# GAT layer after a graph convolution: n of the last two tiles by a dot product on VectorE, first-half leaky relus inside the loop, GpSimd's work released by events

### What does this kernel compute?

```
def reference(x, adj, L0_gnn_W, L0_gnn_b, L1_gnn_W, L1_gnn_a):
    # x [8, 1024, 256]; adj [1024, 1024] int32, symmetric, with the diagonal; W0 [256, 512]; W1 [256, 128]; a [2, 128, 1]
    h = maximum(layernorm(x), 0)
    mi, mj = h @ Wi.T, h @ Wj.T                    # Wi, Wj: halves of W0
    x = x + deg * (mi + b) + adj @ mj              # deg: the row's count of neighbours
    X = maximum(layernorm(x), 0)
    h = X @ W1
    e = leaky_relu(h @ a[0] + transpose(h @ a[1]), 0.2)      # e[i, j] = s[i] + n[j]
    alpha = softmax(e - 1e9 * (1 - adj), axis=-1)
    return x + concatenate([alpha @ h, h], axis=-1)
```

### What does the change do?

The two columns n of row tiles 6 and 7 are no longer taken from hh. TensorE spreads the column W1 a[1] of wa as a row, ScalarE copies it to SBUF (wa_row), VectorE multiplies the centred and rectified tile with it, sums along the row, and scales the sum by rstd; TensorE spreads that column. The relu of xn now lies in VectorE's centring. The spreads of tiles 0 to 3 move into the middle of the loop's last neighbour sum, and the first-half leaky relus of row tiles 0 and 1 into the loop's last pass on ScalarE; row tile 1 is in two halves as well. The copy of hh of tile 7 moves behind the first exponentials. The row extreme of the second half of row tile 0 starts from that of the first, so the small reduce between them goes. GpSimd makes masks 2, 3 and 4 after given events of the loop and masks 5, 6 and 7 after given scores; its adds of h to x wait for later scores, two at a time; VectorE makes no mask. The rows of the adjacency are loaded in another order, and the filler matmuls ahead of attention go from 11 to 6.

```diff
@@ -19,10 +19,11 @@
 O_BANKS = 2
 ROW_BUFFERS = 4
 COUNTED = 2
-ROWS_IN = (6, 7, 4, 3, 0, 5, 1, 2)
+DIRECT = 2
+ROWS_IN = (6, 7, 0, 1, 2, 3, 4, 5)
 ACT_MASKS = {4: 0, 5: 1}
-POOL_MASKS = {1: 4, 2: 6, 3: 7, 4: 5, 7: 2}
-DVE_MASKS = {3: 3}
+LOOP_MASKS = {4: 2, 5: 3, 6: 4}
+LATE_MASKS = {2: 5, 3: 6, 4: 7}
 X_LOADS = [(0, 1), (2, 3), (4, 5, 6, 7)]
 POOL_CENTERS = (4, 5, 6, 7)
 PAIRS = 4
...
@@ -44,6 +45,8 @@
 
     halves = [slice(0, N // 2), slice(N // 2, N)]
     COUNTED_FROM = T - COUNTED
+    DIRECT_FROM = T - DIRECT
+    EARLY = T // 2
 
     widths = [len(X_LOADS[0]) * D] + K * [2 * D] + [len(X_LOADS[1]) * D, len(X_LOADS[2]) * D, SMALL, P]
     starts = [P * sum(widths[:n]) for n in range(len(widths))]
...
@@ -85,8 +88,12 @@
         mi_b = sb("mi_b", [P, T, D])
         agg = sb("agg", [P, 2, D])
         hh = sb("hh", [P, T, HC])
+        wa_row = sb("wa_row", [P, D])
+        dot_products = sb("dot_products", [P, DIRECT, D])
+        dot = sb("dot", [P, DIRECT])
+        n_column = sb("n_column", [P, DIRECT])
         neg_max = sb("neg_max", [P, T])
-        neg_max_part = sb("neg_max_part", [P, 2])
+        neg_max_part = sb("neg_max_part", [P, 1])
         deg = sb("deg", [P, COUNTED])
         den = sb("den", [P, T])
         den_half = sb("den_half", [P, 2])
...
@@ -261,13 +271,25 @@
 
 
             for t in range(T):
+                if t in LOOP_MASKS:
+                    if t < COUNTED_FROM:
+                        pool.wait_ge(x1_ready, t + 1)
+                    else:
+                        pool.wait_ge(xn_ready[1], t)
+                    pool.sem_inc(pool_passed)
+                    make_mask(LOOP_MASKS[t])
                 pool.wait_ge(moments_ready[1], t + 1)
                 pool.sem_inc(pool_passed)
                 inverse_deviation(1, slice(t, t + 1), t + 1)
-                if t in POOL_MASKS:
-                    make_mask(POOL_MASKS[t])
+
+            for scored, t in LATE_MASKS.items():
+                pool.wait_ge(scores_ready, scored)
+                pool.sem_inc(pool_passed)
+                make_mask(t)
 
             for t in range(T):
+                if t % 2 == 0:
+                    pool.wait_ge(scores_ready, 5 + t // 2)
                 add_hh(t)
 
         @block.scalar
...
@@ -320,7 +342,7 @@
                 act.wait_ge(t_done[1], t + 1)
                 act.activation(h2T[:, :, P * t:P * t + P],
                                t_bank[t % 2][:, 0:K * P].rearrange("p (k c) -> p k c", k=K),
-                               ACT.Relu).then_inc(h2_ready, 1)
+                               ACT.Copy).then_inc(h2_ready, 1)
 
             def hh_copy(t):
                 act.wait_ge(rstd_ready[1], t + 1)
...
@@ -328,10 +350,16 @@
                 act.activation(hh[:, t, :], hh_bank[t % 2][:, 0:HC], ACT.Copy,
                                scale=rstd[:, 1, t:t + 1]).then_inc(hh_ready, 1)
 
+            def spread_wa():
+                act.wait_ge(wa_spread, 1)
+                act.copy(wa_row[:], n_bc[:, N // 2:N // 2 + D]).then_inc(wa_row_ready, 1)
+
             def leaky(t, cols=slice(0, N)):
 
-                act.wait_ge(n_spread, T if cols.stop == N else T // 2)
+                act.wait_ge(n_spread, EARLY if cols.stop == N // 2 else T)
                 act.wait_ge(hh_ready, t + 1)
+                if t < COUNTED:
+                    act.wait_ge(deg_ready, t + 1)
                 if t >= ROW_BUFFERS:
                     act.wait_ge(pt_done, 2 * (t - ROW_BUFFERS + 1))
                 act.activation(row[t % ROW_BUFFERS][:, cols], n_bc[:, cols], ACT.Prelu, bias=hh[:, t, S_COL:S_COL + 1],
...
@@ -351,6 +379,9 @@
             for t in range(T):
                 if t + 2 < T:
                     adj_columns(t + 2)
+                if t == T - 1:
+                    leaky(0, halves[0])
+                    leaky(1, halves[0])
                 if t >= 2:
                     hi2(t - 2)
                 if t >= 3:
...
@@ -358,16 +389,16 @@
                 if t == 2:
                     for late in range(COUNTED_FROM, T):
                         count_neighbours(late)
+                if t == 4:
+                    spread_wa()
                 if t in ACT_MASKS:
                     make_mask(ACT_MASKS[t])
             hi2(T - 2)
             hh_copy(T - 3)
-            leaky(0, halves[0])
             hh_copy(T - 2)
             hi2(T - 1)
-            hh_copy(T - 1)
             leaky(0, halves[1])
-            leaky(1)
+            leaky(1, halves[1])
 
             def exponent(t):
                 scores = row[t % ROW_BUFFERS]
...
@@ -391,6 +422,8 @@
                 exponent(t)
                 if t - 1 in ACT_HALVES:
                     copy_pT_half(t - 1)
+                if t == 0:
+                    hh_copy(T - 1)
                 if t < T - 2:
                     leaky(t + 2)
             copy_pT_half(T - 1)
...
@@ -426,8 +459,26 @@
 
             def center2(t):
                 dve.wait_ge(moments_ready[1], t + 1)
-                dve.tensor_scalar(xn[:, t, :], xs[:, t, :], moments[:, 1, t, 0:1], None,
-                                  ALU.subtract).then_inc(xn_ready[1], 1)
+                dve.tensor_scalar(xn[:, t, :], xs[:, t, :], moments[:, 1, t, 0:1], 0.0, ALU.subtract,
+                                  ALU.max).then_inc(xn_ready[1], 1)
+
+            def dot_n(t):
+
+                n = t - DIRECT_FROM
+                dve.wait_ge(xn_ready[1], t + 1)
+                dve.wait_ge(wa_row_ready, 1)
+                dve.sem_inc(dve_passed)
+                dve.tensor_tensor_reduce(dot_products[:, n, :], xn[:, t, :], wa_row[:], 1.0, 0.0, ALU.mult, ALU.add,
+                                         dot[:, n:n + 1]).then_inc(dot_ready, 1)
+
+            def scale_n(t):
+
+                n = t - DIRECT_FROM
+                dve.wait_ge(dot_ready, n + 1)
+                dve.wait_ge(rstd_ready[1], t + 1)
+                dve.sem_inc(dve_passed)
+                dve.tensor_tensor(n_column[:, n:n + 1], dot[:, n:n + 1], rstd[:, 1, t:t + 1],
+                                  ALU.mult).then_inc(n_column_ready, 1)
 
             def mj_rest(t):
                 dve.wait_ge(rstd_ready[0], t // 2 + 1)
...
@@ -508,11 +559,6 @@
                 bn(1, t)
                 aggregate_bn(1, t)
 
-            def make_mask(t):
-
-                dve.wait_ge(adj_loaded[t], 16)
-                dve.tensor_scalar(mask[t], mask_raw[:, t, :], -NEG, NEG, ALU.mult, ALU.add).then_inc(mask_dve, 1)
-
             for t in range(COUNTED_FROM):
                 first_layer(t)
                 stats2(t)
...
@@ -521,37 +567,42 @@
                 center2(t)
                 if t < K:
                     attention_sums(t)
-                if t in DVE_MASKS:
-                    make_mask(DVE_MASKS[t])
             for t in range(COUNTED_FROM, T):
                 add_neighbours(t)
                 stats2(t)
                 center2(t)
+                dot_n(t)
+            for t in range(DIRECT_FROM, T):
+                scale_n(t)
 
             def mask_ready(t):
                 if t in ACT_MASKS.values():
                     dve.wait_ge(mask_act, list(ACT_MASKS.values()).index(t) + 1)
-                elif t in DVE_MASKS.values():
-                    dve.wait_ge(mask_dve, list(DVE_MASKS.values()).index(t) + 1)
                 else:
-                    dve.wait_ge(mask_pool, list(POOL_MASKS.values()).index(t) + 1)
-
-            def score_rows(t, cols, lowest):
+                    order = [*LOOP_MASKS.values(), *LATE_MASKS.values()]
+                    dve.wait_ge(mask_pool, order.index(t) + 1)
+
+            def score_rows(t, cols, start, lowest):
 
                 buffer = row[t % ROW_BUFFERS][:, cols]
-                return dve.tensor_tensor_reduce(buffer, buffer, mask[t][:, cols], -1.0, FAR, ALU.add, ALU.min, lowest)
+                return dve.tensor_tensor_reduce(buffer, buffer, mask[t][:, cols], -1.0, start, ALU.add, ALU.min, lowest)
 
             def first_scores(half):
-                dve.wait_ge(leaky_ready, half + 1)
-                mask_ready(0)
-                dve.sem_inc(dve_passed)
-                score_rows(0, halves[half], neg_max_part[:, half:half + 1]).then_inc(part_scores, 1)
+                dve.wait_ge(leaky_ready, 2 * half + 1)
+                if half == 0:
+                    mask_ready(0)
+                    dve.sem_inc(dve_passed)
+                    score_rows(0, halves[0], FAR, neg_max_part[:]).then_inc(part_scores, 1)
+                else:
+                    dve.wait_ge(part_scores, 1)
+                    dve.sem_inc(dve_passed)
+                    score_rows(0, halves[1], neg_max_part[:], neg_max[:, 0:1]).then_inc(scores_ready, 1)
 
             def scores(t):
-                dve.wait_ge(leaky_ready, t + 2)
+                dve.wait_ge(leaky_ready, t + 3)
                 mask_ready(t)
                 dve.sem_inc(dve_passed)
-                score_rows(t, slice(0, N), neg_max[:, t:t + 1]).then_inc(scores_ready, 1)
```

(50 more changed lines are left out.)

### Where does the old version spend its time?

The page is one execution under the profiler, slowest core; times in us unless marked ns, Lnnn a source line. Parts: engine busy times, 40 slices in busy tenths (PEclk is TensorE's granted clock), DMA queues, the critical chain, the costliest instruction groups (busy, mean ns, idle before and its releaser), DMA issues.

```text
span 74.9 us, 1397 instructions; the slowest of 8 cores (72.9 to 74.9 us)
## 1 busy us (share of the span) xinstructions
PE 66.9 (89%) x465; PEld 56.1 (75%) x465; DVE 52.6 (70%) x132; ACT 48.4 (65%) x87; POOL 31.3 (42%) x55
## 2 busy tenths in 40 slices
PE   3995799798999999999999787968999999999960
PEld 1333488465889999999999664446899999999950
DVE  1009889853435699999999945699689999994410
ACT  3404517295999915999781593899999898863000
POOL 1003315999999043399993479990000000000000
DMA  0799999999999999998400000000000030210431
GB/s 0 124 361 234 282 278 280 341 269 337 339 308 332 324 321 352 332 306 256 190 22 0 4 0 0 0 0 0 0 9 0 8 132 0 93 47 0 140 114 35
DMA packets 4183, 11.56 MB, mean 154 GB/s; under 512 B 464, under 2 KB 976, under 8 KB 4176
## 3 DMA queue, kind: packets, MB, share of 16 engines
q1 hardware_dynamic: 4032, 11.41, 49.1%
q10 hardware_dynamic: 144, 0.07, 0.3%
HBM read 10.42 MB, written 1.05 MB: 153 GB/s over the span
## 4 chain that ended last, share of the span: by engine, by line
PE 63%; ACT 12%; DMA 6%; issue 6%; DVE 5%; POOL 4%; DVEq 0%; ACTq 0%; POOLq 0%
PE single L761 17%; PE single L670 10%; PE single L671 10%; PE pair L606 10%; DMA xs<-in_front 6%; PE pair L601 6%; POOL xn L239 4%; ACT adj_t_raw L380 3%; ACT adj_t_raw L337 3%; ACT hh L328 2%; DVE stats L403 2%; PE single L601 2%; PE single L651 2%; PE single L641 2%; ACT hT_hi L282 1%
## 5 line engine op out<-in xcount | busy, mean ns | idle before, releaser
L670 PE MATMUL single<-mj_hi,adjT 128*128 128x258 f32 (+1 forms) x64 | 16.1, 291 | 0.0
L761 PE MATMUL single<-hh,adj_t_raw 128*128 128x128 f32 x128 | 15.7, 276 | 0.1
L671 PE MATMUL single<-mj_lo,adjT 128*128 128x256 f32 x64 | 15.6, 282 | 0.0
L761 PEld LDWEIGHTS single<-hh,adj_t_raw 128*128 128x128 f32 x128 | 14.9, 192 | 0.3 <-DVE adj_t_raw L563 0.3
L542 DVE CUSTOM_DVE_ANT_0 adj_t_raw<-adj_t_raw,mask_raw 128x1024 f32<-128x1024 f32 (+1 forms) x9 | 11.0, 1226 | 2.5 <-ACT adj_t_raw L337 2.5
L670 PEld LDWEIGHTS single<-mj_hi,adjT 128*128 128x128 f32 x64 | 12.1, 189 | 0.2
L671 PEld LDWEIGHTS single<-mj_lo,adjT 128*128 128x128 f32 x64 | 12.1, 188 | 0.0
L218 POOL TENSOR_SCALAR rstd<-moments 128x1 f32<-128x1 f32 (+1 forms) x12 | 3.4, 284 | 15.4 <-DVE moments L407 15.0
L403 DVE BATCH_NORM_STATS2 stats<-xs 128x6 f32<-128x256 f32 x16 | 6.5, 422 | 4.6 <-DMA xs<-in_front 4.4
L606 PE MATMUL pair<-ident,adj_t_raw 128*128 128x128 f32 x64 | 8.7, 276 | 1.0 <-ACT adj_t_raw L377 0.5
L337 ACT ACTIVATE adj_t_raw<-n_bc,hh 128x1024 f32<-128x1024 f32 (+1 forms) x9 | 9.0, 1014 | 0.4 <-PE n_bc L693 0.4
(11 more groups left out here) (69 smaller groups left out, 108.1 us busy)
## 6 DMA issues: line engine op xcount, KB each, us to landing
adj_t_raw<-in_adj_t SPq DMA_DIRECT2D x8, 512.0 KB, 14.0
mask_raw<-in_adj SPq DMA_DIRECT2D x8, 512.0 KB, 20.2
out<-xs SPq DMA_DIRECT2D x3, 256.0 KB, 2.4
xs<-in_front SPq DMA_DIRECT2D x2, 256.0 KB, 5.2
wl_raw<-in_front SPq DMA_DIRECT2D x2, 256.0 KB, 4.7
xs<-in_front SPq DMA_DIRECT2D x1, 512.0 KB, 7.0
small<-in_front SPq DMA_DIRECT2D x1, 384.0 KB, 8.0
out<-xs SPq DMA_DIRECT2D x1, 128.0 KB, 2.0
```

Of the source, the lines that this page charges most:

```text
L670: nc.tensor.matmul(bank[:, 0:width], w, mj_hi[:, j, 0:width], start=j == 0, stop=False)
L671: ins = nc.tensor.matmul(bank[:, 0:D], w, mj_lo[:, j, :], start=False, stop=j == T - 1)
L761: ins = nc.tensor.matmul(o_bank[t % O_BANKS][:, 0:H], pT[t % 2][:, j, :], hh[:, j, 0:H], start=j == 0, stop=j == T - 1)
```

### What were the times without the change?

| | us |
|---|---|
| median of 3 runs (76.41 to 76.79) | 76.77 |
| the profiled execution's own time | 77.06 |
| its span, slowest core | 74.9 |
| spans of the eight cores | 72.9 to 74.9 |
| busy: TensorE matmuls | 66.9 |
| busy: VectorE | 52.6 |
| busy: ScalarE | 48.4 |
| busy: GpSimd | 31.3 |

### What did the forecast say?

TensorE's gapless attention was taken to set the end, started by a fixed chain behind row tile 0's second leaky relu. Minus 1.7, minus 0.5, minus 0.2 and plus 0.3 summed to minus 2.1 us: 74.6 us, range 73.9 to 75.7.

### What happened to the run time?

Run time went down by 2.4%.

The changed kernel takes 74.81 us (median of 4 runs, 74.72 to 74.83), the kernel before 76.75 (76.41 to 76.79) beside it. The ratio is 0.9761 with a 95% interval of 0.9724 to 0.9798: 1.94 us faster, against the 2.1 forecast. The ratios of the experiments leave out three executions that ran much longer than the others of their kernel: one of the 19 of the kernel before (77.3 us) and two of the ten of experiment two (79.7 and 81.6 us).

The account below looks back on a forecast made before the run.

Parts of the forecast that it names:

- plus 0.3: Attention's start: the copy of hh of tile 7 now lies between first exponentials and next relu, adding 0.3 us.
- The end is set by TensorE's steady attention, behind a fixed chain: Attention: TensorE works without a gap, 2.66 us a row tile, started by a fixed ScalarE chain after row tile 0's second relu.
- GpSimd's late masks and adds: Attention: deferred masks and adds fall beside reads of PSUM, so TensorE's stretch keeps its length.
- n of the last tiles by a dot product, minus 1.7 us: Last add to second leaky relu: about 2.7 us instead of 4.4, as n leaves the route through hh.
- The 0.15 us for the scaling: Between dot product or power and relu: scaling n takes 0.15 us, followed by a spread of 0.35.
- The add earlier by 0.5 us: Loop's end: with masks elsewhere VectorE's last add waits for TensorE alone and starts at 41.75 instead of 42.24.
- Loop longer by 0.6 us: Neighbour loop: TensorE's last product comes some 0.6 us later, for four spreads and two transposes of wa inside it.
- First scores without GpSimd beside them, minus 0.2 us: Attention's start: the first scores no longer meet GpSimd's work, saving 0.2 us.
- A fall of the granted clock as the strongest way to slower: Attention: fewer fillers and a gap drop the clock to 1.2 GHz, doubling two row tiles: 79.9 us; chance of slower 0.06.

Follow-up runs that it names:

- experiment two: The changed kernel with GpSimd's schedule and row load order of before, dot product and early leaky relus kept; 76.31 us, ratio 0.9957 to the kernel before.

### Why was the prediction right on the time, and which steps missed?

The kernel fell from 76.75 to 74.81 us, forecast 74.6. The mechanisms held, but one was read as belonging to every core, and it belongs to the late one. By stages, from the last core of before to that of the changed kernel, the four terms of the forecast (minus 1.7, minus 0.5, minus 0.2, plus 0.3) measured minus 1.47, minus 0.42, minus 0.33 and plus 0.26, so the errors partly cancelled.

- **The main cause.** About half of the gain is the shorter route of n (net of what the change added to the loop and to attention), half the end of a lateness that two of eight cores had in the profiled execution and that set the slowest. With the dot product taken out and the clock kept up by 11 filler matmuls, the kernel took 75.66 us (ratio to the kernel before 0.9918, where the whole change has 0.9761) and each core needed 49.5 us from the first neighbour product to the end, against 48.4 to 48.5 with it. With GpSimd's new schedule alone, the kernel before fell from 76.65 to 75.64 us (ratio 0.9882), and no core was late.
- **The end is set by TensorE's steady attention, behind a fixed chain: held.** A row tile costs 0.87 + 1.79 us before and after. From the first exponential to the end the cores need 24.29 us before and 24.55 after, and the difference is the copy of hh that the change put there (0.26; 0.3 was forecast). GpSimd's late masks and adds cost nothing in that stretch: with them alone, in the kernel before, it took 24.3 us too.
- **n of the last tiles by a dot product, minus 1.7 us: held, mis-sized.** From the last add to the leaky relu it is 4.37 us before and 2.90 after, so minus 1.47. The power ended 2.17 us after the add, as forecast. Scaling and spread with their hand-overs took 0.73, not 0.50. The 0.15 us for the scaling stood on no row of the trace before; the two scalings took 0.42.
- **The add earlier by 0.5 us: held on the core that was read, with a cause that was only half named.** It moved from 42.24 to 41.63 us, of which 0.19 is that the later core began its loop earlier; the change made 0.42. The prediction blamed VectorE's mask and one add of 1.29 us that met GpSimd's mask. Those are on every core, where they cost little: an ordinary core's last add still started only 0.59 us after the last neighbour product; the schedule brought it to 0.46. What made it 1.48 on the slowest core was GpSimd's first mask, which waited 1.25 us for its load of the adjacency and, with the next mask, then fell on VectorE's add and centring (0.75 and 1.15 us instead of 0.42 and 0.37). Moving the first four masks one tile later, in one line, brought the kernel before to 75.83 us from 76.65. The late load is not the only way to it: in the changed kernel with GpSimd's old schedule, a core whose first mask waited for nothing was late as well (50.1 us from first neighbour product to end), since the mask began together with an add, which took 1.27 us.
- **Loop longer by 0.6 us: held** (18.23 to 18.83 us). The prediction counted it as the price of the change as a whole. In truth 0.4 of it, the four early spreads, bought nothing: with spreads and first-half relus back behind the loop the kernel took 74.32 us beside 76.40 of the kernel before (ratio 0.9717, interval 0.9689 to 0.9745; with them 0.9761, interval 0.9724 to 0.9798). These two were not run side by side and their intervals overlap, so the times alone do not show it. The traces do: without the early spreads every core needed 47.99 to 48.07 us from the first neighbour product to the end, with them 48.43 to 48.48, and on the slowest cores the loop is 0.4 shorter and every later stage the same to 0.01. One part of the change is a loss.
- **First scores without GpSimd beside them, minus 0.2 us: held, but the term was short.** From relu to exponential it went from 2.02 to 1.69 us, minus 0.33. With GpSimd's new schedule alone it was 1.83, so GpSimd's part is 0.19, as forecast. The sum forgot the small reduce between the halves, which the change also removes; it fits the other 0.14, but no run undid it alone.
- **A fall of the granted clock as the strongest way to slower: did not happen, but stood close.** Over its runs the changed kernel showed a mean clock of 0.998 on two cores and 1.00 on the others. Without the dot product and with the same 6 fillers, a lower mean clock (0.974 to 0.977) stood on 19 of 80 spans of cores, in the trace a fall to 0.50 for some 3 us, and the time was 76.35 us; with 11 fillers it was 75.66, on another chip, and no core of 40 fell. On the first chip the one execution without a fall took 75.60. With the dot product and GpSimd's old schedule a single core of 64 fell. The fall cost the core 1.0 us (25.30 against 24.29 from the first exponential to the end), not the 5.3 that the prediction gave it.
- **The parts do not add.** With the dot product and the early relus but GpSimd's old schedule the kernel took 76.31 us (ratio 0.9957), and its cores that were not late needed as long as an ordinary core of the kernel before (49.4 to 49.5 us). Its last mask, 1.04 us long, met the scaling of n, whose two instructions took 1.14 us instead of 0.42. The dot product moves work onto VectorE at just the time when GpSimd made a mask, so it needs the new schedule.

The blocking follows a rule of the Trainium skill, the page "SBUF — State Buffer", section "SBUF: two separate sides": VectorE and GpSimd share one port pair under an exclusive lock, which VectorE also wants when an operation has two SBUF inputs or runs in a mode that uses both ports. The traces agree: adds and scalings with two SBUF inputs grew beside a mask (0.42 to 1.29, 0.42 to 1.14 us). Centrings, which read one tensor from SBUF, grew too (0.37 to 1.15); whether they run in such a mode no run here shows.

### What carries over to other kernels?

Where the metric is the slowest of several cores, compare its stages with an ordinary core's before costing a change: 0.95 us of 50.4 was a lateness that two of eight cores had, and moving four of GpSimd's masks by one tile took most of it away (49.5 us on every core). Work off the critical path on an engine that runs in order should not hang on the arrival of a load when a neighbour's work can be held up by it. Here it was released by an event after which VectorE had little that a mask would hold up, and all eight cores then needed the same from the first neighbour product to the end, within 0.05 us. Early work pays only if the engine that does it is short of time later: the early relus filled time that ScalarE had anyway, and their four spreads went into TensorE's full loop.

### What did the runs show of the hardware?

- Five filler matmuls made the difference for the clock, as far as two chips can be compared. Ahead of the first transposes of attention TensorE was idle for 1.31 us behind 5 recorded fillers on the core that fell; after it had taken up work again, during the products behind those transposes, its granted clock went to 0.50 of full speed. Another core of the same execution had the same gap and kept 1.00. With 11 fillers (and 0.23 us of idle time), on another chip, no core of 40 fell, against 19 of 80. The Trainium skill's page "TensorE: Matmul & The Clock Gate", section "What's actually happening", says that the gate depends on how busy the array was of late and knows two levels. This trace agrees on the levels, with stretches at 1.00 and 0.50 and, where it changed, mixed ones at 0.65.
- A fall of the clock by half for 3 us cost 1.0 us. TensorE had waits to give up in that stretch (a core whose clock stayed up was idle for 0.4 us of it), which accounts for a part of the difference.
- An instruction on a single column (128x1) can lose 0.7 us to a mask of 128x1024 on GpSimd (two scalings, 0.42 us together, took 1.14), nearly as much as an add of 128x256 (0.42 to 1.29 us). Being short does not protect it.
